# One comparison in three to ScalarE, expert lists in pairs, and constants by transfer in an expert-choice kernel

**Profiler page.** How to read it: one execution, slowest core, us unless ns; L and a number is a source line. 1 busy time by engine, 2 the same in 40 slices (tenths; PEclk the granted TensorE clock), 3 DMA queues, 4 the chain that set the end, 5 groups by cost and what they waited for, 6 DMA issues and landing times. The chain is left out here.

```text
span 964.9 us, 15090 instructions
## 1 busy us (share of the span) xinstructions
PE 788.9 (82%) x4624; PEld 461.8 (48%) x4624; DVE 588.1 (61%) x1326; ACT 457.7 (47%) x758; POOL 517.8 (54%) x440
## 2 busy tenths in 40 slices
PE   4579999999999999999999999831147999999760
PEld 1134455455455455455455445521146687777550
DVE  4257778788788788788788785338775223332120
ACT  3546766765765765765765764300002423333330
POOL 2545746746746746746745753011007646888875
PEclk7699999999999999999999999755556778889895
DMA  1000030010010010010010000010001223434432
GB/s 51 8 12 13 1 104 22 16 39 23 15 37 22 15 37 22 15 37 22 15 37 24 26 27 15 26 34 0 0 1 44 38 45 57 68 67 70 67 31 27
DMA packets 48267, 29.58 MB, mean 31 GB/s; under 512 B 10332, under 2 KB 43868, under 8 KB 48220
## 3 DMA queue, kind: packets, MB, share of 16 engines
q1 hardware_dynamic: 36956, 20.32, 7.7%
q0 software_dynamic: 11264, 8.66, 6.7%
HBM read 14.93 MB, written 13.83 MB: 30 GB/s over the span
## 5 line engine op out<-in xcount | busy, mean ns | idle before, releaser
L755 DVE TENSOR_REDUCE nmax<-scores 128x2 f32<-128x1024 f32 x128 | 151.4, 1218 | 18.8 <-PE scores L1025 17.4
L667 ACT ACTIVATE pT<-scores 128x1024 f32<-128x1024 f32 x128 | 129.8, 1038 | 62.8 <-PE scores L1042 61.7
L574 POOL TENSOR_TENSOR p_sum<-p_sum,pT 128x1024 f32<-128x1024 f32 x64 | 150.9, 2357 | 6.5 <-POOL p_sum L574 5.7
L1532 POOL DMA_INDIRECT out<-y,idx x64 | 101.8, 1591 | 45.1 <-DVE y L1611 20.8
L1524 POOL DMA_INDIRECT g_sb<-table_scratch,idx x64 | 65.3, 1020 | 92.3 <-issue 89.2
L582 POOL TENSOR_SCALAR rstd<-var 128x4 f32<-128x4 f32 x32 | 6.2, 193 | 192.8 <-DVE var L812 192.8
L565 POOL TENSOR_TENSOR p_sum<-pT 128x1024 f32<-128x1024 f32 x32 | 75.4, 2358 | 56.6 <-ACT pT L667 54.6
L1579 ACT ACTIVATE hT<-scores,b 128x512 f32<-128x512 f32 x64 | 42.8, 688 | 75.6 <-PE scores L1657 75.5
L1667 PE MATMUL tmisc<-w,hT 128*128 128x128 f32 x512 | 69.8, 303 | 2.3 <-ACT hT L1579 2.3
L1667 PEld LDWEIGHTS tmisc<-w,hT 128*128 128x128 f32 x512 | 69.1, 221 | 3.1 <-ACT hT L1579 2.6
L817 DVE TENSOR_SCALAR row<-h,mv,rstd 128x128 f32<-128x128 f32 x64 | 51.2, 859 | 26.0 <-POOL rstd L585 18.6
(11 more groups left out here) (180 smaller groups left out, 1577.3 us busy)
## 6 DMA issues: line engine op xcount, KB each, us to landing
table_scratch<-row SPq DMA_DIRECT2D x16, 272.0 KB, 2.4
xT<-in_x SPq DMA_DIRECT2D x16, 256.0 KB, 2.7
out<-h SPq DMA_DIRECT2D x16, 256.0 KB, 2.7
w<-in_w SPq DMA_DIRECT2D x16, 256.0 KB, 3.2
g_sb<-table_scratch,idx POOLq DMA_INDIRECT x64, 2.5
out<-y,idx POOLq DMA_INDIRECT x64, 3.3
logits_scratch<-lgT SPq DMA_DIRECT2D x15, 64.0 KB, 2.0
b<-in_b SPq DMA_DIRECT2D x8, 64.0 KB, 3.6
```

The source lines that it names most:

```text
L574: nc.gpsimd.tensor_tensor(p_sum[:, 2 * p:2 * p + 2, :], p_sum[:, 2 * p:2 * p + 2, :], pT[:, kc, 2 * p:2 * p + 2, :], ALU.add).then_inc(sum ...
L667: nc.scalar.activation(pT[:, kc, 2 * p:2 * p + 2, :], s_ps[BANKS["P2", k][0] - 4][:, :, :], ACT.Exp, scale=SC_T).then_inc(p_ok, 1)
L755: nc.vector.tensor_reduce(nmax[:, at:at + 2], s_ps[BANKS["P1", k][0] - 4][:, :, :], AX.X, ALU.max, negate=True).then_inc(max_ok, 1)
L1532: nc.gpsimd.indirect_dma_start(out=out_rows, out_offset=bass.IndirectOffsetOnAxis(ap=idx[:, n // NT, n % NT, j:j + 1], axis=0), in_=y[n % ...
```

**Timings so far.**

| what | us |
|---|---|
| median of three runs (lowest to highest) | 963.8 (961.59 to 964.9) |
| profiled execution, and its span | 966.91, 964.9 |
| stage two's search: one step (of 15), 689.53 to 692.96 | 3.43 |
| VectorE's tiny operation on the digit in a step, mean | 0.154 |
| 64 list matmuls of one expert (L1275) in the chain of waits | 7.2 |
| busy: TensorE, VectorE, ScalarE, GpSimd | 788.9, 588.1, 457.7, 517.8 |
| busy in 662 to 724 us: TensorE, VectorE, ScalarE, GpSimd | 17.28, 48.55, 2.30, 0.00 |
| busy in 876 to 965 us: the same | 48.69, 14.02, 20.69, 64.12 |

**Task.**

```python
logits = x_flat @ Wr                          # 8192 tokens x 8 experts
probs = jax.nn.softmax(logits, axis=0)        # over the tokens
vals, idx = jax.lax.top_k(probs.T, C)         # C = 1024 tokens for each expert
selected = x_flat[idx]
h = jax.nn.gelu(einsum('ecd,edf->ecf', selected, W1) + b1, approximate=False)
out_e = einsum('ecf,efd->ecd', h, W2) + b2
weighted = vals[..., None] * out_e
output = zeros_like(x_flat).at[idx.reshape(-1)].add(weighted.reshape(-1, Dd))
```

**Patch.** In the search ScalarE takes the third candidate (Sign, with a sum over the row), VectorE two. The bit pattern is split into two numbers in float32: the upper half is searched in seven steps, and then a key made of both in eight. The digit is no longer turned into an integer in an instruction of its own. The table of 0 to 63 for the one-hots, which GpSimd wrote with 64 memsets in stage two, comes by a transfer of 1 MB during stage one. Lists are made in groups, of expert 0, 1 and 2, 3 and 4, 5 and 6, and 7: one matmul serves both members of a pair (128x64, of which the two diagonal blocks are used). Stage three's orders on TensorE, ScalarE and VectorE go tile by tile, with the lists of a later group behind a tile's output. The exponentials for the first expert's weights come behind the first tile's Gelu.

```diff
...
 TW = DM + E
-SEARCH_BITS = 30
+HIGH_BITS = 14
+SEARCH_STEP = [float(4 ** (HIGH_BITS // 2 - 1 - i)) for i in range(HIGH_BITS // 2)] \
+    + [float(4 ** (7 - i)) / 65536 for i in range(8)]
+SEARCH_UNIT = [1.0] * (HIGH_BITS // 2) + [1.0 / 65536] * 8
 LO, HI = 16, CAP // 16
+PASS_AT = [float(B * L - CAP)] * 2 + [float(B * L - 2 * CAP)]
...
-    steps = np.array([[k << (SEARCH_BITS - 2 * i - 2) for k in (1, 2, 3)]
-                      for i in range(SEARCH_BITS // 2)], np.int32)
-    c["two_bits"] = np.tile(steps.reshape(1, -1), (P, 1))
+    c["search"] = np.tile(np.concatenate(
+        [(np.arange(1, 4) - 0.5 * SEARCH_UNIT[i] / SEARCH_STEP[i]) * SEARCH_STEP[i]
+         for i in range(len(SEARCH_STEP))] + [PASS_AT]).astype(np.float32)[None, :], (P, 1))
+    bits = (np.arange(HI, dtype=np.float32).view(np.uint32) >> 16).astype(np.uint32)
+    c["iota"] = np.repeat(bits * 65536 + bits, NC * B // 2).astype(np.uint32)\
+        .view(np.int32).reshape(1, -1)
...
+                sp.dma_start(iota[:, :, :].rearrange("p n c -> p (n c)").bitcast(I32),
+                             A["iota"].to_broadcast([P, HI * NC * B // 2])).then_inc(sel_in, 16)
...
+        GROUPS = [(0,), (1, 2), (3, 4), (5, 6), (7,)]
+        GROUP_OF = {e: g for g, members in enumerate(GROUPS) for e in members}
+        HOTS_TO = [4 * sum(len(m) for m in GROUPS[:g]) for g in range(len(GROUPS) + 1)]
+        LISTS_TO = [3 * sum(len(m) for m in GROUPS[:g]) for g in range(len(GROUPS) + 1)]
+        LOW_AFTER = {0: 2, 2: 3, 5: 4}
+        HIGH_AFTER = {2: 2, 4: 3, 7: 4}
+        LIST_AFTER = {1: 2, 3: 3, 6: 4}
...
+        def low_hots(dve, g):
+
+            s, members = g % 2, GROUPS[g]
+            if g >= 2:
+                dve.wait_ge(idx_ps, g - 1)
             else:
                 dve.wait_ge(col_ok, 1)
+            for i, e in enumerate(members):
+                nc.vector.tensor_tensor(hot_lo[s][:, i, :, :], iota[:, 0:LO, :],
+                                        one_column(lo_b, e, LO), ALU.is_equal)\
+                    .then_inc(hot_ok, 1)
+            dve.wait_ge(hot_ok, HOTS_TO[g] + len(members))
+            for i, e in enumerate(members):
+                nc.vector.tensor_tensor(hot_tok[s][:, i, 1, :, :], hot_lo[s][:, i, :, :],
+                                        one_column(col_b, e, LO), ALU.mult).then_inc(hot_ok, 1)
+
+        def high_hots(dve, g):
+
+            if g >= 2:
+                dve.wait_ge(idx_ps, g - 1)
             for half in range(2):
                 at = slice(half * CB // 2, (half + 1) * CB // 2)
+                for i, e in enumerate(GROUPS[g]):
+                    nc.vector.tensor_tensor(
+                        hot_hi[g % 2][:, i, :, at], iota[:, :, at],
+                        one_column(hi_b, e, HI, at), ALU.is_equal).then_inc(hot_ok, 1)
+
+        def row_hots(act, g):
+
+            s, n = g % 2, len(GROUPS[g])
+            if g >= 2:
+                act.wait_ge(idx_ps, g - 1)
+            act.wait_ge(hot_ok, HOTS_TO[g] + n)
+            nc.scalar.mul(hot_tok[s][:, 0:n, 0, :, :].rearrange("p e l n -> p e (l n)"),
+                          hot_lo[s][:, 0:n, :, :].rearrange("p e l n -> p e (l n)"),
                           tok_row[:, 0:1]).then_inc(hot_p_ok, 1)
+        def list_sums(pe, g):
+
+            s, n = g % 2, len(GROUPS[g])
+            pe.wait_ge(hot_p_ok, g + 1)
             for at in range(CB):
                 if at % (CB // 2) == 0:
+                    pe.wait_ge(hot_ok, HOTS_TO[g] + (3 * n if at == 0 else 4 * n))
                 last = nc.tensor.matmul(
+                    list_bank[g][0:n * HI, 0:n * 2 * LO],
+                    hot_hi[s][:, 0:n, :, at].rearrange("p e n -> p (e n)"),
+                    hot_tok[s][:, 0:n, :, :, at].rearrange("p e t l -> p (e t l)"),
                     start=at == 0, stop=at == CB - 1)
             last.then_inc(idx_ps, 1)
...
         @block.gpsimd
         def _(pool):
             nc.gpsimd.memset(ones[:, :], 1.0).then_inc(ones_ok, 1)
-            nc.gpsimd.memset(cur[:, :], 0).then_inc(ones_ok, 1)
-            pool.wait_ge(sel_st, 8)
-            for n in range(HI):
-                nc.gpsimd.memset(iota[:, n, :], float(n)).then_inc(iota_ok, 1)
+            for h in range(2):
+                nc.gpsimd.memset(cur[h][:, :], 0.0).then_inc(ones_ok, 1)
...
+            for i in range(N_STEPS):
+                act.wait_ge(cand_ok, i + 1)
+                x = high if i < HIGH_STEPS else key
+                nc.scalar.activation(flags[:, 2, :], x[:, :], ACT.Sign, bias=cand[:, 2:3],
+                                     scale=-1.0, accum_out=count[:, 2:3]).then_inc(sign_ok, 1)
...
-            step(nc.vector.tensor_copy(prob_top[:, :], prob[:, :].bitcast(BF16)
-                                       .rearrange("p (n h) -> p n h", h=2)[:, :, 1]))
+            bits = prob[:, :].bitcast(I32)
+            step(nc.vector.tensor_scalar(high_i[:, :], bits, 16, None, ALU.arith_shift_right))
+            step(nc.vector.tensor_copy(high[:, :], high_i[:, :]))
...
-            dve.wait_ge(ones_ok, 2)
-            n_steps = SEARCH_BITS // 2
-            step(nc.vector.tensor_copy(cand[:, :], two_bits[:, 0:3]))
-            for i in range(n_steps):
-                shift = SEARCH_BITS - 2 * i - 2
-                x, each = (prob_top, flags_b) if shift >= 16 else (prob, flags)
-                for k in range(3):
-                    nc.vector.tensor_scalar(each[:, k, :], x[:, :], cand[:, k:k + 1].bitcast(F32),
-                                            None, ALU.is_ge, ALU.add,
-                                            accum_out=count[:, k:k + 1]).then_inc(cand_ok, 1)
-                if i + 1 < n_steps:
-                    nc.vector.tensor_tensor(
-                        base[:, :], two_bits[:, 3 * i + 3:3 * i + 6],
-                        cur[:, :].to_broadcast([P, 3]), ALU.bitwise_or).then_inc(sel_st, 1)
+            dve.wait_ge(ones_ok, 3)
+            nc.vector.tensor_copy(cand[:, :], search[:, 0:3]).then_inc(cand_ok, 1)
+            dve.wait_ge(cand_ok, 1)
+            x, found = high, cur[0]
+            for i in range(N_STEPS):
+                if i == HIGH_STEPS:
+                    x, found = key, cur[1]
+                for k in range(2):
+                    nc.vector.tensor_scalar(flags[:, k, :], x[:, :], cand[:, k:k + 1],
+                                            None, ALU.is_lt, ALU.add,
+                                            accum_out=count[:, k:k + 1]).then_inc(count_ok, 1)
+                if i not in (HIGH_STEPS - 1, N_STEPS - 1):
+                    step(nc.vector.tensor_scalar(base[:, :], search[:, 3 * i + 3:3 * i + 6],
+                                                 found[:, :], None, ALU.add))
+                if i == 0:
+                    step(nc.vector.tensor_scalar(low_i[:, :], bits, 0xFFFF, None,
+                                                 ALU.bitwise_and))
+                if i == 1:
+                    step(nc.vector.tensor_copy(low[:, :], low_i[:, :]))
+                if i == 2:
+                    step(nc.vector.tensor_scalar(low[:, :], low[:, :], 1.0 / 65536, None,
+                                                 ALU.mult))
+                dve.wait_ge(sums_ok, i + 1)
+                step(nc.vector.scalar_tensor_tensor(
+                    out=passed[:, :], in0=m_ps[0][:, 0:3], scalar=1.0,
+                    in1=search[:, 3 * N_STEPS:3 * N_STEPS + 3], op0=ALU.mult, op1=ALU.is_le,
+                    accum_out=digit[:, :]))
+                if i not in (HIGH_STEPS - 1, N_STEPS - 1):
+                    nc.vector.scalar_tensor_tensor(
+                        out=cand[:, :], in0=digit[:, :].to_broadcast([P, 3]),
+                        scalar=SEARCH_STEP[i], in1=base[:, :], op0=ALU.mult, op1=ALU.add)\
+                        .then_inc(cand_ok, 1)
+                elif i == HIGH_STEPS - 1:
+                    nc.vector.tensor_copy(cand[:, :], search[:, 3 * i + 3:3 * i + 6])\
+                        .then_inc(sel_st, 1)
                     steps[0] += 1
-
-                dve.wait_ge(sums_ok, i + 1)
-                step(nc.vector.tensor_scalar(passed[:, :], m_ps[0][:, 0:3], float(CAP), None,
-                                             ALU.is_ge, ALU.add, accum_out=digit[:, :]))
-                step(nc.vector.tensor_scalar(digit_i[:, :], digit[:, :], float(1 << shift), None,
-                                             ALU.mult))
-                if i + 1 < n_steps:
-                    nc.vector.tensor_tensor(
-                        cand[:, :], base[:, :], digit_i[:, :].to_broadcast([P, 3]),
-                        ALU.bitwise_or).then_inc(sel_st, 1)
-                    steps[0] += 1
-                step(nc.vector.tensor_tensor(cur[:, :], cur[:, :], digit_i[:, :],
-                                             ALU.bitwise_or))
-            thr = cur[:, :].bitcast(F32)
-
-            nc.vector.tensor_scalar(above[:, :], prob[:, :], thr, None, ALU.is_gt)\
```

(206 more changed lines are left out.)

4 lines of the change are left out of this document (removed).

**After the run.** The edit saved 2.8% of the run time.

The kernel takes 937.19 us (median of 4, 934.16 to 938.88) against 964.35 us before (median of 4, 961.59 to 965.24): a ratio of 0.972, 95% interval 0.9685 to 0.9755. The profiled executions have spans of 933.8 and 964.9 us. The one of the kernel before took 966.91 us in all, more than any of its four timed ones, so the profiles differ by more than the medians.

| stretch | before, us | after, us | difference |
|---|---|---|---|
| start to stage two's first small matmul | 645.11 | 647.45 | +2.3 |
| from there to GpSimd's first gather (search, ranks, first list) | 81.0 | 65.5 | -15.5 |
| first gather to first scatter | 23.9 | 25.8 | +1.9 |
| first scatter to the end | 214.9 | 195.0 | -19.9 |

A forecast was written before the change was run, and what follows sets the result against it. VectorE's serial step was taken to bound the search, TensorE and GpSimd together the expert stage. From 964 us, 17 for the search and 9 for the expert stage came off: 938 us, range 929 to 948.

The forecast's parts named there:

- The search: Threshold search of stage two: some 17 us would leave it, none of it hidden.
- the step's gain: Threshold search: each of 15 steps loses a 0.67 us comparison and a tiny operation of about 0.2 us, 13 us.
- the candidates' copy: Search: the one-off copy, 5.3 us beside GpSimd's 64 memsets, should cost 0.2 us once the memsets go.
- the extra preparation: Search: the integer and key preparation gives back about 1.3 us of the gain.
- The expert stage: TensorE and GpSimd share the path; the changed lists and order would gain net 9 us.
- the bound: Expert stage from first scatter: GpSimd's own work about 183 us plus some 9 us of last-store waits; only idle gaps winnable.
- the share: Expert stage: half of GpSimd's idle gaps come back, as the later paired first list delays gathers and first result up to 4 us.
- the pairs' cost: Expert stage on TensorE: four sums replace seven of 7.2 us each; a pair's list should take 7 to 12 us.

**Why the total was right and two of its steps were not.**

**The main cause.** Two separate gains make the kernel faster. In the search, VectorE's serial step lost a comparison to ScalarE: with all three put back on VectorE a step took 3.33 us instead of 2.66, and the kernel 948.5 us instead of 937.2. In the expert stage, GpSimd no longer waits for the results of the second and fourth tiles: each tile's output product now stands ahead of the next tile's hidden product and of later lists on TensorE, and a wait of 13.65 us before the second tile's scatter is gone. With one list per expert and the new order the kernel still took 939.95 us; with pairs, but the outputs put back behind the next hidden product, 947.4; with both taken back 950.65.

**The search: right, the step's gain a little too large.** I forecast that each of the 15 steps would lose 0.87 us, a comparison of 0.67 and a tiny operation of 0.2. It lost 0.77 (3.43 to 2.66). The 0.10 is in the operations that stayed: the one that reads the matmul's sums starts 0.70 us after the matmul's start where it was 0.63, and from the new candidates to the next comparison it is 0.29 us where it was 0.27; the rest is rounding. 15 steps gave 11.6 us, the candidates' copy 5.1 as forecast, and 1.2 are left over for the extra preparation (1.3 forecast): 15.5 us from the start of stage two to the first gather, for 17 forecast.

**The memsets: right; the transfer in their place had no term.** I forecast that the one-off copy of the candidates, 5.3 us beside GpSimd's 64 memsets, would fall to 0.2 with the memsets gone. It did, and with the memsets back it took 5.29 again. What I put at nothing, without a reason, is the 1 MB that replaces them: it goes down SyncE's queue in the first image's turn, ahead of the expert weights and the first table store. That store is issued 3.8 us later and VectorE waits for it 6.6 us instead of 2.5. With memsets instead of the transfer the kernel took 935.3 us: this part of the change bought nothing that the runs can tell.

**The expert stage: the bound was nearly right, the share was wrong, and so was the reason.** I forecast that GpSimd's own work, 183 us and 9 us of last waits, is the floor from the first scatter to the end, so that only the gaps in which it waits can be won. That held to 3 us: this stretch took 195.0 us, 5 us of them the last transfer's landing. The step that failed is that only half of the gaps would come back, a net gain of 9 us. The gaps of 2.5, 13.65 and 5.15 us add up to 21.3 us, and the stretch became 19.9 us shorter; the first scatter, which now stands 1.9 us further behind the first gather, took that much back, as I had allowed for (up to 4). The net was 18 us (220.8 from the first gather to the end, for 238.8). The forecast credited the lists with the gain and judged the pairs' cost; it did not ask which product stands ahead of the second result on TensorE. In the kernel before, two lists (7.2 us each) and the next tile's hidden product (6.4 us) did. By one profile of each kernel, putting the output first is worth 8.8 to 10.6 us, pairing 2.7 to 4.5, and the rest of the reordering about 4.7; which part of that rest carries it stays open.

**The total.** That 937.2 us came out for 938 forecast is in part luck, because errors cancel. By the profiled spans the search fell 1.5 us short, stage one was 2.3 us longer, for which the forecast had no term, and the expert stage gave 9 us more than forecast: 31.1 us for 26. The medians differ by 27.2 us, as the profiled executions were 2.6 us above the median before and 1.3 us below it after; in which stage those 3.9 us lie, the runs do not show.

**Pairs on TensorE.** I forecast 7 to 12 us for the list of a pair. Three pairs took 9.3 to 9.5 us, 147 ns for a matmul with twice the columns on both sides where a single one takes 112.

**What to carry to other kernels.**

When an engine that issues slowly will be the floor of a stage, read its timeline for the waits that are not its own, and for each ask what stands ahead of the missing result in the order of the engine that makes it. Moving one product ahead of work that nobody waits for yet gave more here (8.8 to 10.6 us) than making that work cheaper (2.7 to 4.5). And a constant that is moved from an engine to a transfer still has to pass through a queue: look at what is issued behind it.

**What the runs showed of the hardware.**

A run of 64 small memsets on GpSimd held VectorE's copy of 128x3 elements for the whole run, 5.29 us beside 5.25 us of memsets, in two different kernels and for int32 and float32; without them it takes 0.17 us. The Trainium skill, "SBUF — State Buffer", section "Who interferes with whom", says that a copy may need the port pair that VectorE shares with GpSimd, and that whoever issues first has that pair for a whole instruction while the other blocks fully. The trace agrees that the copy blocks fully, but it waited for all 64 instructions (0.08 us each, 5.25 / 64), not for one. That it is the ports that held it, no run here shows.

Loads issued behind the 1 MB transfer on SyncE's queue took longer to be issued: the second expert's two bias loads 3.18 us (2.78 to 3.18 in the five kernels with the transfer) against 1.05 without it, its two weight loads 1.59 us against 0.91, though in two of the five they stayed at 0.91. The Trainium skill, "DMA: Bandwidth & Descriptors", section "Issuing engines are not separate DMA queues", says that transfers of all issuing engines end up on the same 16 DMA engines and interleave there; by that, issuing the table from another engine would not by itself have taken its bytes off the engines that the loads use. No run here tried that.
